# Turning the next expert's rows between two products, and the skip products of odd tiles ahead of the turns, in a two-layer state-space and expert kernel

## The edit

In the expert stage TensorE's list becomes up products, turns of the next expert's rows, down products (before: up, down, turns). ScalarE and VectorE get the matching order; on VectorE the high part of the hidden rows becomes a stage of its own behind the low part of the turned rows. The rows are asked for a step sooner and ahead of the weights, the store a step later. In both mixers the skip products of odd tiles are issued ahead of the next tile's turns; those of even tiles stay where they were.

```diff
-                pipelined(sp, 4, E1, 4, (0, load_weights), (1, load_rows), (3, store))
+                pipelined(sp, 5, E1, 4, (0, load_rows), (0, load_weights), (4, store))
...
                         v.tensor_tensor(h[it.s][:, k, :], pU[k][:], gate[it.s][:, k, :], ALU.mult).then_inc(mul.sem, 1)
+
+                def hidden_high(it):
                     dve.wait_ge(down.sem, down.at(it.g - 2))
...
-                pipelined(dve, 4, E1, 4, (1, weights_high), (2, hidden), (1, lows))
+                pipelined(dve, 4, E1, 4, (1, weights_high), (2, hidden), (1, lows), (2, hidden_high))
...
-                pipelined(act, 4, E1, 4, (2, gates), (3, keep), (1, high_part))
+                pipelined(act, 4, E1, 4, (2, gates), (1, high_part), (3, keep))
...
-                pipelined(pe, 4, E1, 4, (2, up_products), (3, down_products), (1, turn))
+                pipelined(pe, 4, E1, 4, (2, up_products), (1, turn), (3, down_products))
...
-                def scan_tile(it):
+                def skip(it):
                     pe.wait_ge(y_first.sem, y_first.at(it.q))
                     pe.wait_ge(y_sum.sem, y_sum.at(it.g - 1))
                     for c in range(CC):
                         t_.matmul(pY[:, c * P:(c + 1) * P], xc[it.gp][:, c, it.b * P:(it.b + 1) * P], skip_d[:, c, :], start=(c == 0), stop=False)
+
+                def skip_odd(it):
+
+                    if it.b % 2:
+                        skip(it)
+
+                def scan_tile(it):
+                    if it.b % 2 == 0:
+                        skip(it)
                     pe.wait_ge(tok.sem, tok.at(it.g))
...
-                pipelined(pe, DEPTH, NT, 8, (12, turn_y), (13, project_out), (11, scan_state), (9, sums_early), (6, project_early), (10, turn_tokens),
+                pipelined(pe, DEPTH, NT, 8, (12, turn_y), (13, project_out), (11, scan_state), (9, sums_early), (6, project_early), (11, skip_odd), (10, turn_tokens),
                           (11, scan_tile), (8, project_z), (11, add_tile), (9, sums_late), (5, project_late))
```

## The computation

```python
# mixer, once on x and once on x reversed (8 heads of 64, state 64)
z, xBC, dt = split(x @ in_w.T)
xBC = silu(causal_conv4(xBC) + conv_b); xh, B, C = split(xBC)
S_t = S_(t-1) * exp(dt * A) + (dt * xh_t) B_t
y = S_t C_t + Dp * xh                       # Dp * xh: the skip term
out = rmsnorm(y * silu(z)) * norm_w @ out_w.T
# experts
g = einsum('ech,ehf->ecf', buf, w_gate); u = einsum('ech,ehf->ecf', buf, w_up)
y = einsum('ecf,efh->ech', silu(g) * u, w_down)
```

## Baseline

| what | us |
| --- | --- |
| time, median of 3 | 4156.92 (4147.85 to 4164.17) |
| the profiled execution: time, span | 4152.7, 4150.7 |
| TensorE busy in the span | 3636.8 (88%) |
| VectorE busy | 2395.7 (58%) |
| ScalarE busy | 1742.8 (42%) |
| GpSimd busy | 1926.1 (46%) |

### Profiler output for the unedited kernel

The page is one execution under the profiler, slowest core; times in us unless marked ns, Lnnn a source line. Parts: engine busy times, 40 slices in busy tenths (PEclk is TensorE's granted clock), DMA queues, the critical chain, the costliest instruction groups (busy, mean ns, idle before and its releaser), DMA issues. The chain is left out here.

```text
span 4150.7 us, 66710 instructions
## 1 busy us (share of the span) xinstructions
PE 3636.8 (88%) x20880; PEld 3011.3 (73%) x20880; DVE 2395.7 (58%) x4749; ACT 1742.8 (42%) x3045; POOL 1926.1 (46%) x1595
## 2 busy tenths in 40 slices
PE   7699969999999999995637999999888679999998
PEld 7467658888888888984525777777677557777776
DVE  6488833333333333334875777777533367777776
ACT  2477623333333333331015655655433245555553
POOL 2588623334333343325823455454355434545443
PEclk9899989999999999996558999999999889999998
DMA  8133221111111111104831111111155411111211
GB/s 293 47 102 105 91 79 50 53 49 54 50 44 60 42 50 50 40 25 125 270 118 56 56 56 51 56 54 50 42 156 166 127 53 55 53 54 52 58 50 32
DMA packets 201059, 319.31 MB, mean 77 GB/s; under 512 B 21808, under 2 KB 143408, under 8 KB 200704
## 3 DMA queue, kind: packets, MB, share of 16 engines
q1 hardware_dynamic: 180800, 262.95, 19.9%
q0 software_dynamic: 18432, 50.36, 3.9%
q10 hardware_dynamic: 1600, 3.15, 0.2%
HBM read 179.59 MB, written 136.77 MB: 76 GB/s over the span
## 5 line engine op out<-in xcount | busy, mean ns | idle before, releaser
L1107 POOL TENSOR_TENSOR m_ht_lo<-m_act,m_ht_hi 128x492 fp32r<-128x492 f32 x320 | 399.9, 1250 | 859.7 <-DVE m_ht_hi L1057 859.7
L1143 ACT ACTIVATE m_gate<-m_pG,m_gate_bias 128x492 f32<-128x492 f32 x320 | 215.1, 672 | 906.3 <-PE m_pG L1192 886.7
L1063 DVE SCALAR_TENSOR_TENSOR m_prod<-m_pH,m_cols,m_gate 128x492 f32<-128x492 f32 x320 | 233.5, 730 | 576.0 <-ACT m_gate L1143 450.3
L1209 PE MATMUL m_pO<-m_w_hi,m_ht_hi 128*123 128x256 f32 x1280 | 362.0, 283 | 1.6 <-issue 1.3
L1209 PE MATMUL m_pO<-m_w_hi,m_ht_lo 128*123 128x256 f32 x1280 | 359.2, 281 | 0.0
L1209 PE MATMUL m_pO<-m_w_lo,m_ht_hi 128*123 128x256 f32 x1280 | 358.7, 280 | 0.0
L1894 POOL TENSOR_TENSOR mb_seg_hi<-mb_da_hi,mb_upto 128x1024 fp32r<-128x1024 f32 x64 | 120.8, 1888 | 411.0 <-DVE mb_yz L2000 367.0
L1894 POOL TENSOR_TENSOR mf_seg_hi<-mf_da_hi,mf_upto 128x1024 fp32r<-128x1024 f32 x64 | 120.8, 1888 | 401.9 <-DVE mf_yz L2000 360.7
L1192 PE MATMUL m_pH<-m_xt_hi,m_w_hi 128*128 128x492 f32 x640 | 246.2, 385 | 10.9 <-issue 10.9
L1192 PE MATMUL m_pH<-m_xt_lo,m_w_hi 128*128 128x492 f32 x640 | 247.8, 387 | 0.0
L1192 PE MATMUL m_pG<-m_xt_lo,m_w_hi 128*128 128x492 f32 x640 | 247.4, 387 | 0.0
(11 more groups left out here) (456 smaller groups left out, 10788.3 us busy)
## 6 DMA issues: line engine op xcount, KB each, us to landing
m_raw<-in_w_experts SPq DMA_DIRECT2D x32, 768.0 KB, 5.0
dram_buf<-zeros SPq DMA_DIRECT2D x41, 480.0 KB, 6.3
m_x_in<-dram_buf SPq DMA_DIRECT2D x40, 492.0 KB
dram_out<-m_out SPq DMA_DIRECT2D x40, 492.0 KB
dram_xt<-c_xt SPq DMA_DIRECT2D x32, 512.0 KB, 4.9
mf_xt<-dram_xt SPq DMA_DIRECT2D x64, 256.0 KB, 2.7
mb_xt<-dram_xt SPq DMA_DIRECT2D x64, 256.0 KB, 2.7
dram_buf<-zeros SPq DMA_DIRECT2D x32, 320.0 KB, 3.6
```

The source lines that it names most:

```text
L1063: v.scalar_tensor_tensor(out=prod[hc % 2][:], in0=pH[hc % 2][:], scalar=cols[:, 0, bass.ds(e, 1), hc:hc + 1].rearrange("p o c -> p (o c)") ...
L1107: p.tensor_tensor(ht[1][:, hc, :], act_f[hc % 2][:], ht[0][:, hc, :].bitcast(F32), ALU.subtract).then_inc(h_low.sem, 1)
L1143: a.activation(gate[hc % 2][:], pG[hc % 2][:], ACT.Identity, bias=gate_bias[u][:, hc:hc + 1]).then_inc(gated.sem, 1)
L1209: last = t_.matmul(pO[half][0:GP, t, :], ht[a][:, hc, sub * GP:(sub + 1) * GP], pj(b, u, hc), start=(t == 0 and hc == 0 and n == 0), stop= ...
```

## On the chip

Faster: a run takes 2.3% less time than it did.

The kernel after takes 4059.98 us in the median of four runs (4056.32 to 4065.77), against 4152.39 us before: a ratio of 0.9774, 95% interval 0.9756 to 0.9791, so 92.4 us less.

The account below looks back on a forecast made before the run. TensorE was taken to set the expert stage's pace, and the mixers' chain to follow TensorE or VectorE by stretch. Terms of 45 + 16 = 61 us gave about 4097 us, range 4070 to 4124 us.

Parts of the forecast that it names:

- 45 us from the expert stage: Expert stage: gain expected from removing TensorE's waits for the split rows and for the rows themselves, about 45 us.
- 16 us from the mixers: Both mixers: 0.5 us less per group of four tiles, over 16 groups in two mixers, 16 us.
- the waits of the expert stage: Expert stage: TensorE's waits for the split rows (35 us) nearly all go, those for later rows (13 us) mostly.
- 35 us of waits for the split rows: Expert stage: rows turned ahead of the down products are split during their 2.1 us, so nearly all 35 us goes.
- 13 us of waits for rows: Expert stage: with rows asked for nearly two steps ahead, 13 us mostly goes; the start counts 1 us.
- VectorE's later high part of the hidden rows: Expert stage: this part comes later, but the down products that need it stand a whole step away.
- the sum of the expert stage: Expert stage: removed waits for split rows and for rows, plus 1 us at the start, give about 45 us.
- the mixers' first kind of tile: Mixers, 1.09 us wait for yt_lo: the 1.0 us of skip products fit; about 0.8 us is left as gain.
- the mixers' second kind of tile: Mixers, 0.70 us wait for yt_lo: turns start 0.3 us later, and VectorE, which the chain follows, is equally late.

## Looking back

### Why the prediction was wrong: the direction and the waits held, two sizes were too small

The forecast was 4097 us with a range of 4070 to 4124; measured were 4059.98. The 61 us forecast were 45 us from the expert stage and 16 us from the mixers. The spans of the two traces differ by 94.7 us: 58.1 in the expert stage and 37.8 in the mixers, less 1.2 elsewhere.

The main cause of the gain, and the larger part, is the expert stage. TensorE had stood still once per expert between turning the next rows and the products that use them, and every other expert also for the rows themselves. With turns ahead of the down products and rows asked for a step sooner, it is busy for 220.16 of 222.2 us, where it had been busy for 232.49 of 280.4. With this part of the change alone, and the mixers as before, the kernel took 4100.06 us, against 4150.37.

**Right: the waits of the expert stage.** The prediction counted 35 us of waits for the split rows and 13 us of waits for rows, less a little. TensorE's idle time there fell by 45.9 us (47.9 to 2.0). The down products do hide both copies, and VectorE's later high part of the hidden rows cost nothing: the one wait of 0.9 us at the very end was there before too.

**Wrong: the sum of the expert stage took only waits.** The same products also ran faster, and TensorE's busy time fell by 12.3 us; this term was missing. In the kernel before, the granted clock was at half (1.2 in place of 2.4 GHz) for 21.4 us of the stage, 4.3 of them at the start and the rest in five short stretches. After the change it was at half for 4.8 us, all at the start. Each row below is one step of the stage, from first up product to first up product: its start and end, its length, the busy time (and records) of TensorE, of its weight loads, of VectorE, ScalarE and GpSimd, then the granted clock and the share and rate of the DMA. The first three are of the kernel before: a step with such a stretch, a step whose turns had waited for rows, and a step with neither; the last is of the kernel after:

```profile
3206.39:3215.96 9.57, 8.43 (x48) 7.89 (x49) 3.37 (x8) 2.72 (x6) 5.17 (x3) 0.82 0.43 136
3127.90:3137.19 9.29, 7.12 (x48) 6.33 (x49) 3.30 (x8) 2.72 (x6) 5.23 (x3) 1.00 0.57 176
3119.94:3127.90 7.96, 6.91 (x49) 6.36 (x49) 3.30 (x8) 2.72 (x6) 5.23 (x3) 1.00 0.54 158
3104.88:3111.72 6.84, 6.84 (x51) 6.37 (x50) 3.95 (x8) 2.66 (x7) 5.93 (x5) 1.00 0.71 212
```

The five steps with a stretch at half clock were busy for 8.2 to 8.4 us where the step with neither took 6.9: 7 us in all. Turns behind a wait for rows add 0.2 us to the busy time, 3 us over the 15 steps that had one. The wait for the split rows adds less than 0.1 us a step, some 2 us over the stage.

The half clock went with two waits in one step. Four traces have the expert stage as before: that of the kernel before and three of kernels in which the mixers alone were changed. In them 61 steps waited for rows and then for the split rows, and 18 of these had a stretch at half clock, which began within 1 us of the first up product. Of the 63 steps that waited for the split rows alone, about 1.1 us each, none had one. With the rows asked for early, but turned in the old order, 10.4 us went off the busy time and 13.1 us off the idle time, while 34 us of waits of about 1.1 us each stayed, and no half clock was left behind the start. The opposite half, the new order with the rows asked for as late as before, made the kernel slower than before, 4312.27 us, with 148.4 us of waits for rows and 220 of 437 us at half clock. This fits the Trainium skill, "TensorE: Matmul & The Clock Gate", section "HAM oscillation — how this bites in real kernels", which describes a matmul kernel whose waits for the next slice of data slow the clock, so that work behind each wait starts slow. Why 18 of the 61 steps were hit, and not the others with the same two waits, no run settled.

**Right: the mixers' first kind of tile.** Where the turns had waited 1.1 us (the second tile of each group), the skip products fit in, and about 0.8 us was to be won. Moved in that tile alone, a group of four tiles took 47.53 us in the backward mixer (48.37 before) and 47.36 in the forward one (48.28).

**Wrong: the mixers' second kind of tile.** In the fourth tile of each group the prediction set 1.0 us of skip products against a wait of 0.70 us and took the 0.3 us between them as a delay of VectorE's chain. Both sizes were off. The wait that a row shows is counted from the modelled end of the product before; from start to start the room was larger. Ahead of the turns at 3607.39 us in the kernel before, the last input product starts at 3606.30:

```profile
3606.30 0.39 PE L2149 MATMUL mb_bank<-mb_xt,mb_w_lo 128*128 128x512 f32 x1
```

Such products follow each other every 0.23 us, so 3607.39 - 3606.53 = 0.86 us were free. The skip products took 0.89 us in their new place (3620.23 to 3621.12 us after the change), where the old place, behind the turns, had shown 1.0 us. Moved in that tile alone, they left a group of the backward mixer at 48.40 us (48.37 before): nothing lost.

In the forward mixer this second tile even won 0.4 us (47.88 us a group), a term that the prediction did not have. VectorE's sum of y there had waited for the products that come behind the skip products (0.27 us in the row below, of the kernel before):

```profile
2564.45 0.69 DVE L1993 TENSOR_TENSOR mf_y<-mf_bank,mf_y 128x512 f32<-128x512 f32 x1 [0.27 <-PE mf_bank L2214]
```

After the change it follows VectorE's own work with no wait:

```profile
2559.66 0.68 DVE L1995 TENSOR_TENSOR mf_y<-mf_bank,mf_y 128x512 f32<-128x512 f32 x1
```

The backward mixer has a sum of 0.48 us more on VectorE ahead of that place (the row of the experts' result), so there VectorE comes too late to have waited. Per group the backward mixer wins 0.83 us and the forward mixer 1.24 us, where the prediction had 0.5 us each. From the first turns of the second group to those of the last, that makes 11.9 and 17.9 us, 29.8 of the 37.8 us.

**Missing: the end of the mixers.** From the first turns of the last group to the end, the two mixers took 47.9 and 51.4 us, in place of 53.6 and 56.3: 10.6 us less, with 13.6 us at half clock in place of 34.2. The start of the two took 2.7 us more. The prediction had no term for the end. The gain there is more than scatter: in the four traces with the mixers as before the end took 53.5 to 56.3 us, and in the two with both kinds of tile moved 46.7 to 51.4 us. Why the clock was less at half there, no run settled; with the second kind of tile moved alone both ends came to 46.3 and 46.7 us with no half clock.

**The range** was too narrow for its upper gain: each term was bounded by the waits that it could remove, and nothing was left for products that run faster once waits are gone, 12.3 us in the expert stage alone.

### What to carry to other kernels

A wait on TensorE can cost more than its length: sum the idle time, then ask what the granted clock does around it, and leave room for faster products when the waits go. Before setting work into a wait, measure both from start to start of the instructions, not by the idle time in brackets: 0.70 us in brackets was 0.86 us from start to start. A stage that is moved forward needs its data asked for sooner in the same edit: here the new order in the expert stage with the rows asked for as late as before cost 162 us, and with early rows it was worth 35 us in the stage on top of the 24 us that they give by themselves.

### What the runs showed that was not expected

- Waits for rows of no more than 1.3 us each, 13 us in all, cost about as much again in the speed of the products: 10.4 us of busy time went with them when the rows alone were asked for earlier.
- With the rows asked for as late as before, the order that hides the copies made the expert stage take 437.1 us in place of 280.1 us, at a granted clock of 0.75: with standstills of about 5 us in nearly every step (148.4 us in 30) the clock was at half for half of the stage.
- GpSimd's subtraction of the hidden rows (128x320) rose from 871 to 1217 ns in the mean, and its busy time in the stage from 163.47 to 183.65 us, and VectorE's copy of the weights, which now runs at the same time, from 0.97 to 1.61 us in the mean. Both are off the path and cost nothing; no run tested why they got slower.
